# Expert slots: the first gathered rows ahead of the gate weights, and a last sum shared with GpSimd

## Chip, cores and metric

One core of one Trainium2 chip runs the whole kernel. The metric is the device time of one execution in microseconds (us). All arithmetic named here is float32 unless float16 is said.

## The reference, cut to what matters

x has 2 x 512 tokens of 128 values. Four steps follow one another, each with a residual addition: cross attention, a gated recurrent block, cross attention with 16 heads, and a mixture of 8 experts with top 2. Only the last touches the change:

```python
flat_x = layernorm(x).reshape(-1, 128)                  # 1024 tokens
gate = softmax(flat_x @ w_gate.T)                       # 8 experts
scores, idx = top_k(gate, 2)
cw = (one_hot(idx, 8) * scores[..., None]).sum(axis=1)
h = gelu(einsum('td,edh->teh', flat_x, W1) + b1)        # 128 -> 512
y = einsum('teh,ehd->ted', h, W2) + b2                  # 512 -> 128
x = x + einsum('ted,te->td', y, cw)
```

## The kernel before

The tokens stand as 2 halves (b = 0, 1) of 128 partitions x 4 tiles x 128 values. Each engine has a program of its own, written in order by hand; engines meet at semaphores only. `done(ins)` makes an engine wait for its own instruction before it sends the next.

The mixture computes only the chosen experts. The 2048 pairs (token, expert) are sorted by expert into 23 slots (SLOTS) of 128 rows; each slot holds rows of one expert. The order of the last stage:

GpSimd (POOL) fetches the rows of slot n into xg by an indirect DMA (L379), 12 slots ahead, and from then on one fetch and one scatter alternate: the outputs of slots 0 to 18 (BY_DMA = 19) go by indirect DMA (L388) to the DRAM tensor returned. When all 19 have landed (y_sent), SyncE reads returned back into back[:, k, 0] (k = 0, 1) and ScalarE's queue into back[:, k, 1]: four DMAs of 256 KB (L304, L553). The last four slots are added by TensorE instead: give_back multiplies y_out with a 0/1 matrix into two PSUM banks (SUM_BANKS) that second_biases filled first; summed counts the banks that are complete.

VectorE (DVE) does for a slot: normalize_slots (L1246, row minus mean times rstd), take_xgT (L1253, copy the transposed rows from PSUM), stage_w1 (L1241, copy the expert's W1 after reading the expert's number into a register by value_load), take_y (L1259, PSUM to y_out times the row's weight). TensorE (PE) does turn_slots (transpose, L563), product1 (8 passes of 128 columns), product2 (8 passes); ScalarE (ACT) the gelu between them (L547).

Ahead of the loop, VectorE also makes the gate weights: take_weights (softmax's sum, reciprocal and product L1174 to L1176, weigh L1178, both L1181, weight L1182), split_weights (L1186 to L1190, six small operations that each wait for the one before, the weight in three float16 pieces) and mark_parts (part_hot L1195). On TensorE turn_both transposes both, shares multiplies the parts into the order of the slots (16 products of 69 columns), read_weights (L1204) takes them from PSUM as row_weight, which take_y needs.

Before the change VectorE runs: stage_w1(0), take_weights, split_weights, normalize_slots(0), mark_parts, take_xgT(0), normalize_slots(1), stage_w1(1), normalize_slots(2), (3), read_weights, then the loop. TensorE runs: turn_slots(0), turn_slots(1), product1(0), turn_both, shares, turn_slots(2), product1(1), second_biases, turn_slots(3), product2(0), product1(2) and so on.

The end: VectorE adds each PSUM bank to x (L1291, two additions of 128x512), then for each half the two landed blocks (L1299, four more); the second addition of a half writes xn, and SyncE sends that half out (L308).

Of the kernel before, what the change touches and what calls it, by code (L numbers as in the profile page):

```python
# [8 lines left out]
ALU = mybir.AluOpType  # L9
# [4 lines left out]
B = 2  # L14
# [46 lines left out]
def two_layers(nc, i, out):  # L61

    ctx = ExitStack()
    with ctx:
# [193 lines left out]
        gexp_arg, gexp_ready, off_row_ready = sem("gexp_arg"), sem("gexp_ready"), sem("off_row_ready")  # L258
        first_added, row_by_act, normal_ready = sem("first_added"), sem("row_by_act"), sem("normal_ready")
        zeroed, token_in, token_ready, part_ready = sem("zeroed"), sem("token_in"), sem("token_ready"), sem("part_ready")  # L260
# [52 lines left out]
        def _(pool):  # L313
# [63 lines left out]
            for j in range(SLOTS + AHEAD):  # L377
                if j < SLOTS:
                    pool.indirect_dma_start(  # L379
                        out=xg[:, j, :], out_offset=None, in_=table,  # L380
                        in_offset=bass.IndirectOffsetOnAxis(ap=fetch[:, j:j + 1], axis=0)).then_inc(gather_in[j], 16)
                if AHEAD <= j < AHEAD + BY_DMA:
                    n = j - AHEAD
                    if n == 0:
                        pool.wait_ge(dest_ready, 1)
                        pool.wait_ge(zeroed, 16)
                    pool.wait_ge(y_ready, n + 1)
                    pool.indirect_dma_start(  # L388
                        out=returned, out_offset=bass.IndirectOffsetOnAxis(ap=dest[:, n:n + 1], axis=0),
                        in_=y_out[:, n, :], in_offset=None, bounds_check=TOP * B * S - 1,  # L390
                        oob_is_err=False).then_inc(y_sent, 16)


        @block.scalar
        def _(act):
# [142 lines left out]
            for n in range(SLOTS):  # L538
                if n == 1:
                    act.wait_ge(both_psum, 1)  # L540
                    copy(bothT[:, :], bank(3)[0:B * T * E, 0:P]).then_inc(bothT_ready, 1)
# [16 lines left out]
        def _(pe):  # L558
# [323 lines left out]
            turn_slots(0)  # L882
            turn_slots(1)
            for j in range(SLOTS + 1):
                if j < SLOTS:
                    product1(j)
                if j == 0:
                    turn_both()
                    shares()
                if j == 1:  # L890
                    second_biases()
                if j + 2 < SLOTS:
                    turn_slots(j + 2)
                if j >= 1:
                    product2(j - 1)
                if j - 2 >= BY_DMA:
                    give_back(j - 2)
# [4 lines left out]
        def _(dve):  # L902
# [267 lines left out]

            def take_weights():

                dve.wait_ge(gexp_ready, 1)
                done(v.tensor_reduce(g_small[:, 1], g_prob[:, :], X, ALU.add))  # L1174
                done(v.reciprocal(g_small[:, 2], g_small[:, 1]))
                done(v.tensor_tensor(g_prob[:, :], g_prob[:, :], wide(g_small[:, 2], E), ALU.mult))  # L1176
                for b in range(B):
                    last = v.tensor_tensor(weigh[:, b], picked[:, b],  # L1178
                                           g_prob[:, b].unsqueeze(1).to_broadcast([P, TOP, T, E]), ALU.mult)
                done(last)  # L1180
                v.tensor_tensor(both[:, :], weigh[:, :, 0], weigh[:, :, 1], ALU.add).then_inc(both_ready, 1)  # L1181
                done(v.tensor_reduce(weight[:, :], weigh[:, :], X, ALU.add))  # L1182

            def split_weights():

                done(v.tensor_tensor(part[:, 0, :], weight[:, :].rearrange("p b k t -> p (b k t)"), share, ALU.mult))  # L1186
                for c in range(PIECES):
# [75 lines left out]
            dve.wait_ge(w1_in, 16)  # L1263
            stage_w1(0)
            take_weights()
            split_weights()
            normalize_slots(0)
            mark_parts()
            take_xgT(0)
            normalize_slots(1)  # L1270
            stage_w1(1)
            for n in range(2, FIRST_ROWS):
                normalize_slots(n)
            read_weights()
            for j in range(SLOTS + 1):
                if j + 1 < SLOTS:
                    take_xgT(j + 1)
                if j + 2 < SLOTS:
                    stage_w1(j + 2)
                if j >= 1:  # L1280
                    take_y(j - 1)
# [6 lines left out]

            for b in range(B):
                dve.wait_ge(summed, b + 1)  # L1290
                v.tensor_tensor(x[:, b], by_tile(bank(SUM_BANKS[b])), x[:, b], ALU.add).then_inc(first_added, 1)  # L1291
            for b in range(B):
                for k in range(TOP):
                    dve.wait_ge(back_in[TOP * b + k], 16)
                    if k == 0:
                        dve.wait_ge(first_added, b + 1)
                    else:
                        dve.wait_ge(half_added, b + 1)
                    v.tensor_tensor((x, xn)[k][:, b], by_tile(back[:, k, b]), x[:, b], ALU.add).then_inc(  # L1299
                        (half_added, res_ready)[k], 1)  # L1300

# [92 lines left out]
```

## Time and profile before

| | us |
|---|---|
| median of 3 runs | 145.74 |
| the 3 runs | 145.35, 150.77, 145.74 |
| the profiled execution, its own time | 144.92 |
| its span (first to last recorded instruction) | 143.1 |
| busy PE, VectorE, ScalarE, GpSimd | 125.3, 94.6, 62.4, 70.7 |

All times of rows are microseconds from the start of the span. What lies around the span is 144.92 - 143.1 = 1.8 us. Two engines of the table can be busy at once; a TensorE that is busy is not one that runs at its peak.

### The profile page before, as it was taken

The numbers are of one execution on the slowest core, as the hardware profiler recorded it, in microseconds if no ns is written. First come the engines' busy times: TensorE is split into PE (matmuls) and PEld (weight loads), VectorE is DVE, ScalarE is ACT, GpSimd is POOL, SyncE is SP. The second block draws the span as 40 slices with busy tenths as digits, with TensorE's granted clock in tenths as the row PEclk, the third lists the DMA queues.
The fourth block names the chain that finished last, engine by engine and source line by source line (L and its number), as shares of the span: only waits on it lengthen the run. The fifth ranks groups of instructions, "written<-read, shape, count | busy, mean of one in ns | idle before, by whom it ended". The sixth has DMA issues, their size and how long they took to land.

```text
span 143.1 us, 3052 instructions
## 1 busy us (share of the span) xinstructions
PE 125.3 (88%) x900; PEld 100.7 (70%) x900; DVE 94.6 (66%) x308; ACT 62.4 (44%) x175; POOL 70.7 (49%) x83
## 2 busy tenths in 40 slices
PE   6998999999999998898771389999999999999930
PEld 2663897645777585786330376999999999999920
DVE  6697775625469999987777832666677776620082
ACT  1202244724627645468924033655556655543000
POOL 0142126000032775494967777877787877771000
PEclk9999999999999999999999779999999999999998
DMA  5999989991030000002202122111122222112603
GB/s 88 369 295 357 235 321 431 364 323 46 0 121 30 0 0 0 2 5 74 76 1 55 42 55 60 56 49 47 48 46 38 55 37 50 54 42 83 230 0 149
DMA packets 7680, 15.51 MB, mean 108 GB/s; under 512 B 1134, under 2 KB 4590, under 8 KB 7408
## 3 DMA queue, kind: packets, MB, share of 16 engines
q1 hardware_dynamic: 5312, 10.99, 22.5%
q0 software_dynamic: 1344, 2.58, 7.9%
q10 hardware_dynamic: 1008, 1.73, 3.8%
q8 instruction: 8, 0.13, 0.4%
q14 instruction: 8, 0.07, 0.1%
HBM read 12.15 MB, written 3.35 MB: 108 GB/s over the span
## 4 chain that ended last, share of the span: by engine, by line
PE 62%; DVE 19%; POOL 8%; issue 6%; DVEq 1%; ACT 0%; POOLq 0%
PE psum L560 58%; PE psum L563 5%; POOL row_hot L363 4%; POOL probs L351 2%; DVE small L1035 2%; DVEq L1238 1%; DVE stats L914 1%; DVE shifted L1042 1%; DVE rows L1299 1%; DVE small L1047 1%; DVE small L1051 1%; DVE v_band L951 1%; POOL rows L358 1%; POOL rows L330 1%; DVE xg L1246 1%
## 5 line engine op out<-in xcount | busy, mean ns | idle before, releaser
L547 ACT ACTIVATE hT<-psum,setup 128x128 f32<-128x128 f32 x92 | 26.2, 368 | 28.1 <-PE psum L560 28.1
L379 POOL DMA_INDIRECT xg<-table,fetch x23 | 22.8, 991 | 7.9 <-issue 5.8
L560 PE MATMUL psum<-xgT,w_now 128*128 128x128 f32 x184 | 25.4, 282 | 0.5 <-DVE xgT L1253 0.5
L560 PE MATMUL psum<-w,hT 128*128 x184 | 24.3, 275 | 0.0
L560 PEld LDWEIGHTS psum<-xgT,w_now 128*128 128x128 f32 x184 | 23.2, 198 | 0.9 <-DVE xgT L1253 0.9
L388 POOL DMA_INDIRECT returned<-y_out,dest x19 | 19.9, 1048 | 5.8 <-issue 4.6
L560 PEld LDWEIGHTS psum<-w,hT 128*128 128x128 f32 x184 | 22.4, 192 | 0.0
L1259 DVE TENSOR_SCALAR y_out<-psum,row_weight 128x128 f32<-128x128 f32 x23 | 8.1, 350 | 18.4 <-PE psum L560 18.2
L329 POOL TENSOR_SCALAR var_eps<-rows 128x4 f32<-128x4 f32 x7 | 1.8, 256 | 32.0 <-DVE rows L917 32.0
L560 PE MATMUL psum<-zeros 128*128 128x512 f16 x54 | 15.2, 424 | 1.2 <-DVE zeros L934 1.2
L1241 DVE COPY w_now<-w 128x512 f32 x23 | 10.0, 434 | 2.9 <-issue 2.3
L563 PE MATMUL psum<-setup,xg 128*128 128x128 f32 x23 | 6.6, 287 | 5.4 <-DVE xg L1246 5.4
L351 POOL TENSOR_TENSOR probs<-shifted,small 128x512 f32<-128x512 f32 x8 | 8.4, 1051 | 5.3 <-DVE small L1051 3.8
L560 PEld LDWEIGHTS psum<-val,probs1T 128*128 128x128 f32 x64 | 7.9, 190 | 4.0 <-ACT probs1T L403 4.0
L560 PE MATMUL psum<-val,probs1T 128*128 128x136 f32 x64 | 9.4, 290 | 1.4 <-ACT probs1T L403 1.4
L560 PE MATMUL psum<-key,xT 128*128 128x32 f32 (+1 forms) x32 | 10.0, 441 | 0.5 <-DVE bias L955 0.4
L560 PEld LDWEIGHTS psum<-zeros 128*128 128x128 f16 x54 | 5.5, 110 | 6.9 <-issue 2.2
L563 PEld LDWEIGHTS psum<-setup,xg 128*128 128x128 f32 x23 | 3.3, 144 | 6.8 <-DVE xg L1246 6.0
L1246 DVE TENSOR_SCALAR xg<-xg 128x128 f32<-128x128 f32 x23 | 8.1, 355 | 0.0
L403 ACT ACTIVATE probs1T<-psum 128x512 f32<-128x512 f32 x8 | 4.8, 597 | 7.6 <-PE psum L563 7.6
L560 PE MATMUL psum<-y_out,late 128*128 128x128 f32 x64 | 7.6, 275 | 0.0
L560 PE MATMUL psum<-xT,gate_T 128*128 128x512 f32 x16 | 7.5, 601 | 0.0
(174 smaller groups left out, 219.7 us busy)
## 6 DMA issues: line engine op xcount, KB each, us to landing
w<-in_w SPq DMA_DIRECT2D x2, 2048.0 KB, 11.8
returned<-nothing SPq DMA_DIRECT2D x1, 1024.0 KB, 10.6
table<-rows SPq DMA_DIRECT2D x2, 260.0 KB, 3.4
xT<-in_xT ACTq DMA_DIRECT2D x2, 256.0 KB, 5.6
late<-in_x SPq DMA_DIRECT2D x2, 256.0 KB, 5.1
gate_T<-in_gate_T ACTq DMA_DIRECT2D x1, 512.0 KB, 9.8
wq<-in_wq SPq DMA_DIRECT2D x1, 512.0 KB, 10.6
wo1T<-in_wo1T SPq DMA_DIRECT2D x1, 512.0 KB, 11.0
```

Of the source, the lines that this page charges most:

```text
L351: pool.tensor_tensor(probs1[:, t % 2], shifted1[:, t % 3], small1[:, 2, t % 3, :].unsqueeze(2).to_broadcast([P, H, J]), ALU.mult).then_inc ...
L363: last = pool.tensor_scalar(row_hot[:, b, k, t, :], minus_lane[:, :], minus_row[:, b, k, t:t + 1], value[:, b, k, t:t + 1], ALU.is_equal, ...
L379: pool.indirect_dma_start(out=xg[:, j, :], out_offset=None, in_=table, in_offset=bass.IndirectOffsetOnAxis(ap=fetch[:, j:j + 1], axis=0)). ...
L388: pool.indirect_dma_start(out=returned, out_offset=bass.IndirectOffsetOnAxis(ap=dest[:, n:n + 1], axis=0), in_=y_out[:, n, :], in_offset=N ...
L403: return nc.scalar.activation(o, x, ACT.Copy)
L547: nc.scalar.activation(hT[:, n % 3, c, :], bank((5, 7)[n % 2])[:, P * c:P * c + P], ACT.Gelu, bias=b1[:, bass.ds(which, 1), c]).then_inc(g ...
L560: return nc.tensor.matmul(o, lhsT, rhs, start=start, stop=stop, skip_group_check=True)
L563: return nc.tensor.transpose(o, x, ident[0:k, 0:k])
L1035: v.tensor_reduce(small1[:, 0, t % 3, :], bank(SCORE_BANKS[t % 4]).rearrange("p (h j) -> p h j", j=J), X, ALU.max).then_inc(max1_done, 1)
L1241: v.tensor_copy(w1_now[:, n % 3, :], w1[:, bass.ds(which[n], 1), :].rearrange("d e f -> d (e f)")).then_inc(w1_ready, 1)
L1246: v.tensor_scalar(xg[:, n, 0:D], xg[:, n, 0:D], xg[:, n, D:D + 1], xg[:, n, D + 1:D + 2], ALU.subtract, ALU.mult).then_inc(normal_ready, 1)
L1259: v.tensor_scalar(y_out[:, n, :], bank(n % 2)[:, 0:D], row_weight[:, n:n + 1], 1.0 / UNIT, ALU.mult, ALU.mult).then_inc(y_ready, 1)
```

## The change

On VectorE the first slots' operations are put between the parts of the gate weights' work, which is cut in smaller functions; on TensorE product1(0) stands ahead of turn_slots(1), and turn_both, shares and second_biases stand later; ScalarE's copy of bothT stands ahead of slot 2's gelu where it stood ahead of slot 1's. At the end GpSimd adds back[:, 1, 1] to back[:, 0, 1], VectorE does five additions in place of six (the last takes GpSimd's sum), and for half 0 the PSUM bank is added last. The new take_probs is L1173 to L1176, weigh_choice is L1178 and L1181 (weigh twice, both), take_weights keeps weight (L1182) and gets the first product of split_weights (L1186), and split_weights keeps its other five operations.

```diff
+            for k in range(TOP):
+                pool.wait_ge(back_in[TOP + k], 16)
+            pool.tensor_tensor(back[:, 0, 1], back[:, 0, 1], back[:, 1, 1], ALU.add).then_inc(pair_added, 1)
...
-                if n == 1:
+                if n == 2:
                     act.wait_ge(both_psum, 1)
                     copy(bothT[:, :], bank(3)[0:B * T * E, 0:P]).then_inc(bothT_ready, 1)
...
             turn_slots(0)
-            turn_slots(1)
             for j in range(SLOTS + 1):
                 if j < SLOTS:
                     product1(j)
-                if j == 0:
-                    turn_both()
-                    shares()
-                if j == 1:
-                    second_biases()
-                if j + 2 < SLOTS:
+                if j < 2:
+                    turn_slots(j + 1)
+                elif j + 2 < SLOTS:
                     turn_slots(j + 2)
                 if j >= 1:
                     product2(j - 1)
+                if j == 1:
+                    turn_both()
+                    shares()
+                    turn_slots(3)
+                if j == 2:
+                    second_biases()
...
             stage_w1(0)
+            take_probs()
+            normalize_slots(0)
+            weigh_choice()
+            take_xgT(0)
             take_weights()
-            split_weights()
-            normalize_slots(0)
-            mark_parts()
-            take_xgT(0)
             normalize_slots(1)
             stage_w1(1)
-            for n in range(2, FIRST_ROWS):
+            take_xgT(1)
+            split_weights()
+            normalize_slots(2)
+            stage_w1(2)
+            mark_parts()
+            for n in range(3, FIRST_ROWS):
                 normalize_slots(n)
-            read_weights()
             for j in range(SLOTS + 1):
-                if j + 1 < SLOTS:
+                if 1 <= j < SLOTS - 1:
                     take_xgT(j + 1)
-                if j + 2 < SLOTS:
+                if 1 <= j < SLOTS - 2:
                     stage_w1(j + 2)
+                if j == 1:
+                    read_weights()
...
-            for b in range(B):
-                dve.wait_ge(summed, b + 1)
-                v.tensor_tensor(x[:, b], by_tile(bank(SUM_BANKS[b])), x[:, b], ALU.add).then_inc(first_added, 1)
-            for b in range(B):
-                for k in range(TOP):
...
-                    v.tensor_tensor((x, xn)[k][:, b], by_tile(back[:, k, b]), x[:, b], ALU.add).then_inc(
-                        (half_added, res_ready)[k], 1)
+            for k in range(TOP):
+                dve.wait_ge(back_in[k], 16)
+                if k > 0:
+                    dve.wait_ge(half_added, k)
+                v.tensor_tensor(x[:, 0], by_tile(back[:, k, 0]), x[:, 0], ALU.add).then_inc(half_added, 1)
+            dve.wait_ge(half_added, TOP)
+            dve.wait_ge(summed, 1)
+            v.tensor_tensor(xn[:, 0], by_tile(bank(SUM_BANKS[0])), x[:, 0], ALU.add).then_inc(res_ready, 1)
+            dve.wait_ge(summed, 2)
+            v.tensor_tensor(x[:, 1], by_tile(bank(SUM_BANKS[1])), x[:, 1], ALU.add).then_inc(half_added, 1)
+            dve.wait_ge(half_added, TOP + 1)
+            dve.wait_ge(pair_added, 1)
+            v.tensor_tensor(xn[:, 1], by_tile(back[:, 0, 1]), x[:, 1], ALU.add).then_inc(res_ready, 1)
```

## Rows read from the trace of the kernel before

**Rows 1.** The page, chain that ended last, by engine.

```profile
PE 62%; DVE 19%; POOL 8%; issue 6%; DVEq 1%; ACT 0%; POOLq 0%
```

**Rows 2.** Stretches: length, busy PE, PEld, DVE, ACT, POOL; PEclk, DMA, GB/s.

```profile
81.20:84.40 3.20, 3.20 (x27) 2.97 (x27) 0.81 (x4) 0.89 (x4) 2.29 (x4) 0.57 0.21 44
...
126.00:137.20 11.20, 11.11 (x100) 10.92 (x98) 1.88 (x6) 2.28 (x8) 2.62 (x3) 1.00 0.31 111
```

**Rows 3.** Timeline, gate weights: start, us, engine, line, op, [idle before].

```profile
75.86 0.43 DVE L1241 COPY w_now<-w 128x512 f32 x1 [0.88 <-issue]
...
76.69 0.23 DVE L1176 TENSOR_TENSOR g_prob<-g_prob,g_small 128x64 f32<-128x64 f32 x1
...
79.06 0.34 DVE L1246 TENSOR_SCALAR xg<-xg 128x128 f32<-128x128 f32 x1
79.32 1.35 DVE L1195 TENSOR_TENSOR part_hot<-tile_hot,piece 128x1104 f16<-128x1104 f16 x1
...
79.46 0.33 PE L563 MATMUL psum<-setup,xg 128*128 128x128 f32 x1 [3.97 <-DVE xg L1246]
```

**Rows 4.** Timeline, first slots, from the first xgT to product1(2).

```profile
80.59 0.28 DVE L1253 COPY xgT<-psum 128x128 f32<-128x128 f32 x1
...
81.45 1.91 PE L560 MATMUL psum<-xgT,w_now 128*128 128x128 f32 x8
...
83.37 0.95 PE L560 MATMUL psum<-part_hot,row_hot 128*128 128x69 f16 x16
...
85.93 1.98 PE L560 MATMUL psum<-wo1T,bothT 64*128 64x512 f32 x4
...
88.90 1.06 PE L560 MATMUL psum<-xgT,w_now 128*128 128x128 f32 x8
```

**Rows 5.** Timeline, GpSimd's longest DMA, last fetch, last scatter; slot 22 normalized.

```profile
114.80 1.52 POOL L388 DMA_INDIRECT returned<-y_out,dest  x1 [0.30 <-DVE y_out L1259]
116.62 0.97 POOL L379 DMA_INDIRECT xg<-table,fetch  x1 [0.30 <-DVE y_out L1259]
...
122.01 0.34 DVE L1246 TENSOR_SCALAR xg<-xg 128x128 f32<-128x128 f32 x1
...
128.25 0.98 POOL L388 DMA_INDIRECT returned<-y_out,dest  x1 [0.30 <-issue]
```

**Rows 6.** Fetches of xg, issue to landing: slot 0 (74.06), then slot 22.

```profile
DMA to landing us min/median/max: 2.8/2.8/2.8
...
DMA to landing us min/median/max: 3.6/3.6/3.6
```

**Rows 7.** The four DMAs back: durations in ns, starts; then issue to landing.

```profile
L304 SPq DMA_DIRECT2D late<-returned x2: 339/386/434, 130.4 to 130.8; - x2
...
DMA to landing us min/median/max: 3.0/3.4/3.9
...
L553 ACTq DMA_DIRECT2D late<-returned x2: 353/404/455, 130.5 to 130.9; - x2
...
DMA to landing us min/median/max: 3.3/3.7/4.2
```

**Rows 8.** Timeline of VectorE's last additions.

```profile
137.15 0.69 DVE L1291 TENSOR_TENSOR rows<-psum,rows 128x512 f32<-128x512 f32 x1 [0.20 <-PE psum L560]
...
138.54 0.69 DVE L1299 TENSOR_TENSOR xn<-late,rows 128x512 f32<-128x512 f32 x1
139.15 0.69 DVE L1299 TENSOR_TENSOR rows<-late,rows 128x512 f32<-128x512 f32 x1
139.94 0.69 DVE L1299 TENSOR_TENSOR xn<-late,rows 128x512 f32<-128x512 f32 x1
```

**Rows 9.** Groups by line, GpSimd: count, busy us, mean ns, idle before.

```profile
L358 POOL TENSOR_TENSOR rows<-rows,bo 128x512 f32<-128x512 f32 x2 | 2.4, 1182 | 0.0
```

**Rows 10.** Timeline, GpSimd and VectorE both reading SBUF.

```profile
66.29 1.83 POOL L363 TENSOR_SCALAR row_hot<-minus_lane,minus_row,setup 128x128 f16<-128x128 f16 x2 [2.06 <-DVE minus_row L1121]
...
66.68 0.42 DVE L1104 TENSOR_TENSOR lead<-rows 128x256 f32<-128x256 f32 x1
```

More of the change, by code:

```diff
@@ L258, in two_layers @@
         gexp_arg, gexp_ready, off_row_ready = sem("gexp_arg"), sem("gexp_ready"), sem("off_row_ready")
-        first_added, row_by_act, normal_ready = sem("first_added"), sem("row_by_act"), sem("normal_ready")
+        pair_added, row_by_act, normal_ready = sem("pair_added"), sem("row_by_act"), sem("normal_ready")
         zeroed, token_in, token_ready, part_ready = sem("zeroed"), sem("token_in"), sem("token_ready"), sem("part_ready")
@@ L1169, in shift_logits, with take_probs @@
                 v.tensor_tensor(g_shift[:, :], g_shift[:, :], wide(moments[:, :, :, 1], E), ALU.mult).then_inc(gexp_arg, 1)
-            def take_weights():
+            def take_probs():
                 dve.wait_ge(gexp_ready, 1)
@@ L1176, in take_weights, with weigh_choice @@
                 done(v.tensor_tensor(g_prob[:, :], g_prob[:, :], wide(g_small[:, 2], E), ALU.mult))
+            def weigh_choice():
                 for b in range(B):
@@ L1181, in take_weights @@
                 v.tensor_tensor(both[:, :], weigh[:, :, 0], weigh[:, :, 1], ALU.add).then_inc(both_ready, 1)
+            def take_weights():
                 done(v.tensor_reduce(weight[:, :], weigh[:, :], X, ALU.add))
+                done(v.tensor_tensor(part[:, 0, :], weight[:, :].rearrange("p b k t -> p (b k t)"), share, ALU.mult))
             def split_weights():
-                done(v.tensor_tensor(part[:, 0, :], weight[:, :].rearrange("p b k t -> p (b k t)"), share, ALU.mult))
                 for c in range(PIECES):
@@ L1287, in _ @@
                     mark_tokens(TOKENS_AT.index(j))
-            for b in range(B):
-                dve.wait_ge(summed, b + 1)
-                v.tensor_tensor(x[:, b], by_tile(bank(SUM_BANKS[b])), x[:, b], ALU.add).then_inc(first_added, 1)
-            for b in range(B):
-                for k in range(TOP):
[L1294 to L1298, printed above, removed]
-                    v.tensor_tensor((x, xn)[k][:, b], by_tile(back[:, k, b]), x[:, b], ALU.add).then_inc(
-                        (half_added, res_ready)[k], 1)
+            for k in range(TOP):
[11 more added lines that the diff above has]
+            v.tensor_tensor(xn[:, 1], by_tile(back[:, 0, 1]), x[:, 1], ALU.add).then_inc(res_ready, 1)
 NAMES = ["x", "xT", "setup0", "setup1", "setup2", "gate_T", "wq1", "wk1", "wv1", "wo1T", "wo1", "bo1", "w1", "w2", "b2", "token"]
```

## The prediction

> **What bounds the kernel now.** I read the page's chain first: TensorE carries 62% of it, VectorE 19% [rows 1]. That says which engines can matter, not where. The change touches two places, so I read those two stretches in the timeline, and between them ask the stretches table whether TensorE has slack through which a gain could be lost. From 126.0 to 137.2 TensorE is busy 11.11 of 11.20 us at the full granted clock [rows 2]: what the slots gain at the front arrives undiminished at the PSUM banks of the end. The reader should see three clocks running side by side at the end:
> - TensorE: the second bank is complete at 137.15, and VectorE starts on it with 0.20 idle ahead [rows 8].
> - GpSimd: its last scatter starts at 128.25 [rows 5]. The four DMAs that read back what was scattered are issued from 130.4 to 130.9 and land at 130.4 + 3.0 = 133.4, 130.5 + 3.3 = 133.8, 130.8 + 3.9 = 134.7 and 130.9 + 4.2 = 135.1 [rows 7]. GpSimd waits 0.30 us, its own hand-over, ahead of every DMA of these rows [rows 5], so it is full, and TensorE's pace does not set it.
> - VectorE: behind 137.15 it does that addition and four of 128x512, the last from 139.94 to 140.63 [rows 8]; 143.1 - 140.63 = 2.47 us for the last output DMA follow.
>
> Today the last two clocks are apart by 2 us: all blocks lie in SBUF at 135.1, VectorE first touches them behind the bank.
>
> **The change, the end.** Removed from behind the second bank: before there are five additions (137.15 to 140.63), after there are two. The two for half 0's blocks go ahead of the banks, the one that joins the two blocks of half 1 goes to GpSimd. If TensorE did not move at all: second bank added at 137.15; the next depends on it. A dependent addition starts 139.94 - 139.15 = 0.79 behind the one before, an independent one 139.15 - 138.54 = 0.61 [rows 8]. So the last starts at 137.94, ends at 138.63, and the gain of this part alone is 140.63 - 138.63 = 2.0 us.
>
> If TensorE is earlier, VectorE's own chain decides: block 0 of half 0 from 133.5, block 1 cannot start before its landing at 134.7, say 134.75; half 0's bank at 134.75 + 0.79 = 135.54; half 1's bank 0.61 later, 136.15; the last 0.79 later, 136.94 to 137.63. The gain is then 140.63 - 137.63 = 3.0 us. The point between the two cases: the second bank must be ready by 136.15, that is 137.15 - 136.15 = 1.0 us earlier than now. Anything beyond 1.0 us is worth nothing, since the blocks' landing takes over.
>
> GpSimd's addition is new there. Its nearest row of that shape with two inputs is 1.18 us [rows 9]. It can start at 135.1 plus a hand-over, and is done near 136.4; it is wanted at 136.94. It has 136.94 - 135.1 = 1.84 us, so the cover is some 0.5 us. Bounds: 0 if it fits, up to what it exceeds 1.84; with a first-use cost of 0.3 (its usual hand-over twice) it still fits. I take 0. It is queued behind GpSimd's last scatter, which started at 128.25, and nothing is queued behind it; only VectorE's last addition waits for it.
>
> The two engines overlap for 0.35 us (block 1's addition runs 134.75 to 135.44, GpSimd from 135.1). In the one place where I can see such a pair, VectorE's subtraction of two SBUF inputs starts at 66.68 and takes 0.42 while GpSimd's pair of operations runs from 66.29 to 68.12 [rows 10]: it neither waited for GpSimd nor was stretched much. The Trainium skill (SBUF — State Buffer, section "SBUF: two separate sides") says otherwise: a VectorE instruction with two SBUF inputs and a GpSimd one that reads SBUF lock each other out for a whole instruction, whoever is first. By that rule, as the trace disagrees with it, I make it a rival with a small chance, below.
>
> **The change, the front.** Between g_prob at 76.69 and the normalize of slot 0 at 79.06 stand eleven small operations, so 2.37 / 11 = 0.215 each [rows 3]. Slot 0's rows have landed at 74.06 + 2.8 = 76.86 [rows 6], so they lie waiting for 2.2 us. After:
> - normalize 0 at 76.95 instead of 79.06. It frees the engine after 0.26 (79.32 - 79.06). Three small operations (weigh twice, both) 0.65: 77.86. The transpose starts 0.40 behind the normalize's start and takes 0.33 [rows 3], done at 77.68, hidden. xgT(0) 77.86 to 78.14 (0.28, [rows 4]); it was at 80.59, behind part_hot (1.35, [rows 3]). product1(0) starts at 78.2 instead of 81.45.
> - weight and part: 2 x 0.215; normalize 1 at 78.55. stage_w1(1) follows: its value_load showed 0.88 idle where the sequencer had been held by a wait [rows 3], and 0 where a long operation hid it. I take the whole 0.88 as upper bound: 79.4 + 0.43 = 79.85. xgT(1) to 80.1, product1(1) at 80.15.
> - the other five of split_weights 1.08, to 81.15; normalize 2; stage_w1(2) with the same bound ends at 82.45; part_hot to 83.75.
> - TensorE meanwhile: product1(1) to 81.1, transpose 2 at 81.6, product2(0) to 82.8, turn_both, then it waits for part_hot; shares 83.8 to 84.75 (0.95 for 16), transpose 3, product1(2) at 85.0 instead of 88.90 [rows 4].
> - what was ahead of product1(2) and is now behind it: product2(0) is not (done), second_biases is, 1.98 for 4 [rows 4]. A slot's product1, transpose and product2 take 1.9 (product1 0.9, since eight passes of 1.06 overlap the next group's). So slot 3's product1 starts at 85.0 + 1.9 + 1.95 = 88.85, where it started at 88.90 + 1.9 = 90.8. TensorE is 1.95 us earlier.
> With no value_load exposed, 2 x 0.4 less at most on VectorE and 0.4 less on TensorE: 2.35. The low end: the granted clock. In 81.2 to 84.4 the mean was 0.57 [rows 2], so product1(0), 1.91 instead of 1.06 [rows 4], ran at 1.2 GHz after TensorE had stood idle for 3.97 us and did one transpose [rows 3]. After the change it idles less than 2 us there. If it falls all the same at the same moment, product1(1) and product2(0) take 0.9 us more each, of which the wait for part_hot (82.95 to 83.8) hides 0.85: 1.95 - 0.95 = 1.0 us earlier. So 1.0 to 2.35, and all of it at or above the 1.0 that the end can use.
>
> Moved waits: no DMA issue is moved. ScalarE's copy of bothT stands one gelu later; TensorE wants it at 86.9, it is long done. read_weights waits for shares (84.75), and take_y(0) is behind it; TensorE's product2(2) wants that bank some 3 us later. GpSimd's fetches are not moved, so rows could be late for an earlier TensorE: the last fetch lands at 116.62 + 3.6 = 120.2, and slot 22 was normalized at 122.01 [rows 5, 6]. At 122.01 - 1.95 = 120.06 it waits 0.15 us, two slots ahead of its transpose. No cost.
>
> **Sum.** Profiled execution: 144.92 - 3.0 = 141.9 us. The profiled execution is the lowest of what is shown: two of the three runs, 145.35 and 145.74, average 145.5, the third (150.77) is apart. A run of that sort would read 145.5 - 3.0 = 142.5, and that is my number. Two per cent, which is what a measurement of this kernel tells from no change, is 2.9 us: the forecast stands on the edge of it.
>
> **Rivals.**
> - *The front gives nothing* (value_load, a clock that stays low longer, TensorE under 1.0 us earlier). Then the end alone: between 2.0 and 3.0, at worst 145.5 - 2.0 = 143.5. Against it: three separate waits of TensorE shrink. Chance 0.10.
> - *GpSimd and VectorE exclude each other* (the rule named above, with the blocks landing in the other order, which are only 0.35 us apart). GpSimd then starts first, block 1's addition waits for it, to 134.75 + 1.18 + 0.1 = 136.0 rather than 134.75: the end is 1.3 us later, gain 1.7, 143.8. If GpSimd takes much longer than 1.18 it gives the same sort of time. Against: rows 10. Chance 0.12.
> - *GpSimd's chain of DMAs moves.* It is now what the end waits for, so each 0.1 us on it is 0.1 us of time. Its DMAs take 0.97, but 1.52 where they met a long VectorE operation [rows 5]; the meetings fall elsewhere now. Two of them lost or won: 2 x 0.55 = 1.1 us at most, 0.4 likely. On the good side 145.5 - 3.5 = 142.0 or below: chance 0.12.
> - *The same chain, worse, so slower than before*: if the earlier VectorE meets GpSimd's fetches in the dense first stretch. From a last scatter 3.0 us later on, the gain is gone; that takes six DMAs of 42 going from 0.97 to 1.52. With ten, 5.5 us, the time is 145.5 + 2.5 = 148. Against: the total of VectorE's work is the same. Chance 0.03.
> - The forecast: 0.63.
>
> **Numbers.** The forecast's own spread is 0.4 us each way, and the two ways to read the base (144.92, 145.74) put 141.9 and 142.7. About half of it is beyond 2.9 us. Faster by over 2%: 0.63 x 0.63 + 0.12 = 0.52; slower by over 2%: 0.02; within: 0.46. The range takes in the end alone and the rival of 1.7 us gain: 141.4 to 144.0.
>
> **What would show it.** Right: product1(0) near 78.2 and product1(3) near 88.9 in the timeline; the second bank's addition right behind half 0's, with the bank waiting for VectorE and not the reverse; last addition 136.9 to 137.6; GpSimd's addition 1.1 to 1.3 us, ended ahead of it. Wrong: idle ahead of the last addition with GpSimd as releaser; the bank still released by TensorE; a last scatter that does not start at 128.25.

## The result and the profile after

| | before | after |
|---|---|---|
| median of the timed runs, us | 145.73 | 144.42 |
| ratio of after to before | | 0.990 (0.9875 to 0.992) |
| profiled execution, own time, us | 144.92 | 144.42 |
| its span, us | 143.1 | 142.5 |

The forecast was 142.5 us, 3.0 us less; the kernel gained 1.3 us by the medians. The range (141.4 to 144.0) did not hold it. The sign was right, the size was less than half. Medians are of all runs; since a few executions of every kernel are longer (150.77 us above), ratios compare on both sides only the runs within 1.5% of the kernel's quickest, and the one profile that was so long (149.76 us, the kernel before with thirty small products) is left out of the table of profiles.

The front first, as timeline of the changed kernel (start, us, engine, line, operation), against [rows 3, 4]. Its first fetch starts at 74.47 and not 74.06, a shift that was there before the first changed instruction (the granted clock of this execution was 0.66 from 10 to 12 us and 0.50 from 12 to 14, where the kernel before had 1.00); take 0.4 off each time.

```profile
77.47 0.35 DVE L1258 TENSOR_SCALAR xg<-xg 128x128 f32<-128x128 f32 x1
...
78.27 0.28 DVE L1265 COPY xgT<-psum 128x128 f32<-128x128 f32 x1
...
78.60 1.83 PE L564 MATMUL psum<-xgT,w_now 128*128 128x128 f32 x8 [0.40 <-DVE xgT L1265]
...
81.03 1.76 PE L564 MATMUL psum<-xgT,w_now 128*128 128x128 f32 x8 [0.38 <-DVE xgT L1265]
...
83.06 1.30 DVE L1207 TENSOR_TENSOR part_hot<-tile_hot,piece 128x1104 f16<-128x1104 f16 x1
83.57 1.61 POOL L379 DMA_INDIRECT xg<-table,fetch  x1 [0.30 <-issue]
...
87.42 1.98 PE L564 MATMUL psum<-wo1T,bothT 64*128 64x512 f32 x4
...
89.33 1.16 PE L564 MATMUL psum<-xgT,w_now 128*128 128x128 f32 x8
```

product1(0) starts at 78.6 - 0.4 = 78.2, as forecast; product1(3) at 89.33 - 0.4 = 88.9 (forecast 88.85, before 90.80). The two ends of the sum came out; what lies between was less exact. product1(1) started at 81.03 - 0.4 = 80.6 (forecast 80.15) and took 1.76 us instead of the 0.95 of the sum, at a granted clock of 0.63; both losses fell into TensorE's wait for part_hot, where the sum had a wait too. New beside it: a fetch of GpSimd that met part_hot and took 1.61 in place of 0.94.

Now the end, the chain that ended last in the changed kernel. Here each line is start, us, what; DMA is from issue to landing.

```profile
129.40 2.17 DMA returned<-y_out,dest
131.57 0.02 issue
131.59 0.34 SPq L304
131.93 0.04 issue
131.97 4.96 DMA late<-returned
136.93 0.02 issue
136.95 0.70 DVE rows L1311
137.65 0.02 issue
137.68 0.69 DVE xn L1314
138.37 0.61 DVE rows L1316
138.98 0.02 issue
139.00 0.69 DVE xn L1319
```

Before, the same stretch of the chain was TensorE up to the second bank [rows 8]. Now it is the last scatter, the second read, and four additions. That is the switch the prediction described, but each link came late: the scatter starts at 129.40 instead of 128.25 [rows 5], the second read takes 4.96 instead of 3.9 [rows 7], so VectorE goes on at 136.95 and not at 134.75. In the timeline, TensorE is done early and GpSimd's addition hides:

```profile
132.23 3.74 PE L564 MATMUL psum<-y_out,late 128*128 128x128 f32 x32
...
134.63 0.69 DVE L1311 TENSOR_TENSOR rows<-late,rows 128x512 f32<-128x512 f32 x1 [1.85 <-DMA late<-returned]
136.95 0.69 DVE L1311 TENSOR_TENSOR rows<-late,rows 128x512 f32<-128x512 f32 x1 [1.63 <-DMA late<-returned]
137.28 1.48 POOL L395 TENSOR_TENSOR late<-late 128x512 f32<-128x512 f32 x1 [6.90 <-DMA late<-returned]
```

Both banks are complete at 132.23 + 3.74 = 135.97, a full us ahead of the second landing. Two things stand out and are what the experiments go after: what delayed the landings, and that both bank additions now stand behind the landing.

### The profile page after: what moved, and what is told of

Its sections match the earlier page's. It is cut to its first block, busy times and chain, and to the rows that moved or that the text cites. A ratio compares the mean times of both kernels' runs of the same rounds, so it can differ in the third digit from the quotient of the medians.

```text
span 142.5 us, 3054 instructions
## 1 busy us (share of the span) xinstructions
PE 126.7 (89%) x900; PEld 101.2 (71%) x900; DVE 94.5 (66%) x307; ACT 62.3 (44%) x175; POOL 72.9 (51%) x84
## 4 chain that ended last, share of the span: by engine, by line
PE 51%; DVE 16%; POOL 13%; DMA 10%; issue 7%; SPq 1%; DVEq 0%; POOLq 0%
PE psum L564 46%; POOL returned L388 5%; PE psum L567 4%; POOL row_hot L363 4%; DMA late<-returned 3%; DMA late<-in_x 3%; POOL probs L351 2%; DVE small L1041 2%; DMA xg<-table,fetch 2%; DMA returned<-y_out,dest 2%; DVE stats L920 1%; DVE shifted L1048 1%; DVE small L1053 1%; DVE small L1057 1%; DVE v_band L957 1%
## 5 line engine op out<-in xcount | busy, mean ns | idle before, releaser
L379 POOL DMA_INDIRECT xg<-table,fetch x23 | 23.4, 1018 | 7.9 <-issue 5.5
L564 PE MATMUL psum<-xgT,w_now 128*128 128x128 f32 x184 | 26.1, 288 | 0.9 <-DVE xgT L1265 0.8
L564 PE MATMUL psum<-zeros 128*128 128x512 f16 x54 | 15.9, 438 | 1.2 <-DVE zeros L940 1.2
L1258 DVE TENSOR_SCALAR xg<-xg 128x128 f32<-128x128 f32 x23 | 8.6, 376 | 1.2 <-DMA xg<-table,fetch 0.9
L564 PEld LDWEIGHTS psum<-y_out,late 128*128 128x128 f32 x64 | 7.4, 192 | 0.0
```

The lines of the kernel that those rows point to most:

```text
L379: pool.indirect_dma_start(out=xg[:, j, :], out_offset=None, in_=table, in_offset=bass.IndirectOffsetOnAxis(ap=fetch[:, j:j + 1], axis=0)). ...
L564: return nc.tensor.matmul(o, lhsT, rhs, start=start, stop=stop, skip_group_check=True)
L1258: v.tensor_scalar(xg[:, n, 0:D], xg[:, n, 0:D], xg[:, n, D:D + 1], xg[:, n, D + 1:D + 2], ALU.subtract, ALU.mult).then_inc(normal_ready, 1)
```

## The experiments

The ratio is to the kernel before, run beside it on the same chip; the four groups below ran on four chips. "Both" is the changed kernel.

**First group: the parts, one by one.**

*Both, once more.*

> The changed kernel again, beside the others. Theory A (what the end waits for is GpSimd's DMA chain and the landing of the four blocks, both later than forecast): the ratio comes back near 0.990, the last scatter starts 0.7 us or more later, counted from the first fetch, than the 54.2 us of before, and the second pair of blocks lands 4.8 to 5.3 us behind its issue. Rival B (the late landing and the 0.4 us lost before the change's first line were chance of one execution): this profile shows 54.2 us and 3.9 to 4.2 us, and a ratio near 0.985.

Measured: 144.36 us, ratio 0.989 (0.9865 to 0.992). The last scatter started 129.18 - 74.69 = 54.5 us behind the first fetch. This time the reads were quick and the scatter slow:

```profile
129.18 2.96 DMA returned<-y_out,dest
...
132.54 3.95 DMA late<-returned
```

From the scatter's issue to the second landing: 7.3 us; in the first profile of both 7.5 (129.40 to 136.93); before 128.25 to 134.7, 6.5. So about the same us is lost in either link, and rival B (chance of one execution) does not hold for the landing. The 54.5 us speaks against part of theory A: the long fetch of the first profile is an occasional loss.

*The end alone.* The kernel before, with the diff's GpSimd addition and VectorE's last five additions, and nothing of the front.

> Before plus the change of the end alone. Theory A: TensorE stays where it was, the second bank sets the end, the gain is the forecast's 2.0 us, ratio 0.986, which is no worse than both parts together; GpSimd's chain from first fetch to last scatter is the old 54.2 us. Rival C (the gain of both comes mostly from the front): ratio above 0.993.

Measured: 143.95 us, ratio 0.987 (0.983 to 0.992). Nearly the forecast's 2.0 us for this part alone, and not less than both together.

*The front alone.* The changed kernel with the end of before.

> The change of the front alone, the end as before. TensorE ends 1.2 to 1.6 us earlier relative to the first fetch. Theory A: the second bank is no longer followed at once by landed blocks; the banks are added while the blocks land, then four additions 0.79 and 0.61 apart from the landing at about 136.9 or earlier: gain 0.3 to 1.3 us, ratio 0.991 to 0.998, with the same stretched GpSimd chain as in both. Rival C: 0.990 or lower.

Measured: 143.45 us, ratio 0.985 (0.982 to 0.989): a larger gain than theory A's 0.991 to 0.998, as rival C had it, and than both by the medians, though the intervals overlap. Its last additions:

```profile
134.11 0.69 DVE L1306 TENSOR_TENSOR rows<-psum,rows 128x512 f32<-128x512 f32 x1 [2.33 <-PE psum L561]
135.00 0.69 DVE L1306 TENSOR_TENSOR rows<-psum,rows 128x512 f32<-128x512 f32 x1 [0.20 <-PE psum L561]
135.61 0.68 DVE L1314 TENSOR_TENSOR rows<-late,rows 128x512 f32<-128x512 f32 x1
136.75 0.69 DVE L1314 TENSOR_TENSOR xn<-late,rows 128x512 f32<-128x512 f32 x1 [0.46 <-DMA late<-returned]
137.36 0.69 DVE L1314 TENSOR_TENSOR rows<-late,rows 128x512 f32<-128x512 f32 x1
...
138.15 0.69 DVE L1314 TENSOR_TENSOR xn<-late,rows 128x512 f32<-128x512 f32 x1
```

With TensorE early, the old order adds the banks while the blocks are on their way, and only three additions (136.75 to 138.84, 2.1 us) follow the second landing. The new order has four there (136.95 to 139.69, 2.7 us), though GpSimd takes one over. The two parts of the change do not add. With both, the landing is the bound, and by these rows the new order is the better one only while TensorE is late; with the end alone, TensorE's second bank still set the end (its addition at 138.40 started right behind TensorE's last product).

*Both, without GpSimd's addition.*

```diff
-            pool.tensor_tensor(back[:, 0, 1], back[:, 0, 1], back[:, 1, 1], ALU.add).then_inc(pair_added, 1)
...
+            for k in range(TOP):
+                dve.wait_ge(half_added, TOP + 1 + k)
+                dve.wait_ge(back_in[TOP + k], 16)
+                v.tensor_tensor((x, xn)[k][:, 1], by_tile(back[:, k, 1]), x[:, 1], ALU.add).then_inc(
+                    (half_added, res_ready)[k], 1)
```

> Both parts, but VectorE adds both blocks of half 1 itself and GpSimd adds nothing: one addition more behind the bank. Theory A (GpSimd's addition hides behind the chain): 0.8 us slower than both parts, ratio 0.995. Rival D (GpSimd's addition and VectorE's exclude each other and cost what they save): 0.3 us or less between this and both parts.

Measured: 144.18 us, ratio 0.987 (0.984 to 0.991). Not slower than both, so theory A's 0.8 us did not show. Its profile had the long fetch again, at its worst (2.08 us, begun at 82.28, just behind part_hot at 82.25), and its last scatter 55.7 us behind the first fetch. The question is taken up again in the third group.

**Second group: what delays the landings, and a better order.**

Queue q8 carries one packet of 0.02 MB every 9 to 14 us. In the slice from 131 to 132 of both it is there; the columns are packets, MB and the share of 16 engines' time:

```profile
q0 software_dynamic: 25, 0.02, 9.1%
q8 instruction: 1, 0.02, 7.8%
```

7.8% of 16 engines over 1 us is 1.25 us of one DMA engine (the row counts the whole packet, also where it runs past the slice). Theory F, named in the expectations, is that this packet costs the end about 1 us where it falls into the last scatter or the reads, since these are spread over the engines and land only when the slowest share has. In the first profile of before the packet came at 134.4, when the reads were all but done.

*The kernel before, profiled once more.*

> The kernel before, profiled once more. If its first profile (144.92 us, 0.8 us under the median of its timed runs) was a quick one: this one reads 145.3 to 145.9 us, and its chain differs from the first in a nameable place. In the first, the second read of returned landed 3.9 us behind its issue and the last scatter 2.2 us behind its own; the one 16 KB packet of queue q8 (TensorE's instruction fetch, by its rhythm of one per 10 to 12 us) came at 134, behind the reads. Theory F (that packet, met by the chain, costs it about 1 us) expects 3.9 and 2.2 again as long as the packet comes behind 133.5.

Measured: 145.75 us, ratio 0.999 (0.997 to 1.002). The profiled execution took 145.66. Its first fetch starts at 74.46, not 74.06, so a shift of that size comes with the execution, without the change. The packet came at 133.4, while the reads (issued at 131.1) ran, and the second read took 5.4 us; nobody waited for it, as the second bank came at 137.8. So the packet can fall into the reads in the kernel before too, but the reads are off its path there.

*Both, with the instruction fetch moved.*

```diff
-            stay_busy(WARM_UP)
+            stay_busy(6)
+            for _ in range(30):
+                mm(bank(1)[0:32, 0:32], zeros[:, 0:32], zeros[:, 0:32])
```

> Both parts of the change; of TensorE's ten warm-up products at the very start four (128x512) are replaced by thirty of 32x32, which moves every later boundary of its instruction stream by 60 less 8 instructions, some 2.5 us earlier in time. Theory F (in both, front alone and without GpSimd's addition the fetch packet fell between 129 and 132 and took one DMA engine for 0.9 us, on which the last scatter or a read back had a share): the packet comes at 127 to 129, the time from the last scatter's issue to the landing of the second read is 6.2 to 6.6 us instead of 7.3 to 7.7, the time 1 us less than both, ratio 0.982 to 0.984. Rival G (the reads are slow because TensorE, being earlier, reads SBUF at that moment): 7.3 to 7.7 us again, ratio 0.989.

Measured: 142.85 us, ratio 0.981 (0.977 to 0.985). The packet came at 127.6, and the chain reads

```profile
128.35 2.17 DMA returned<-y_out,dest
...
130.92 4.42 DMA late<-returned
```

which is 7.0 us from issue to landing, between the two expectations, as the read took 4.4 here with no packet near it, and not 3.9. The ratio came out slightly better than theory F's 0.982 to 0.984, which lies within its interval. Rival G (TensorE's reading of SBUF slows the reads) finds no support: the second reads of both, once more, and of the front alone took 3.95 and 4.02 us with the same early TensorE.

*The banks first, then the pair of blocks that lands first.* The front alone with its two last loops exchanged:

```diff
-            for b in range(B):
-                for k in range(TOP):
+            for k in range(TOP):
+                for b in range(B):
                     dve.wait_ge(back_in[TOP * b + k], 16)
```

> The front of the change; at the end VectorE adds both PSUM banks first, then the two blocks that land first (one of each half), then the two that land last; GpSimd adds nothing. Behind the second landing two additions are left instead of four. Theory A: against both 1.2 to 1.7 us less, ratio 0.978 to 0.981; against the front alone 0.6 us less. Rival E (an execution's spread hides any order): 0.985 to 0.989.

Measured: 143.0 us, ratio 0.981 (0.977 to 0.986). Behind the second landing stand two additions, 1.28 us. It gained so much although its last scatter was hit hardest of all, the packet having come 1.6 us behind its issue:

```profile
128.23 3.85 DMA returned<-y_out,dest
...
132.47 4.42 DMA late<-returned
```

*The same order with the moved fetch.* The edit of the warm-up as above.

> The same order of additions with the moved instruction fetch. Theories A and F add: 1 us less than with the old place of the fetch, ratio 0.971 to 0.975, unless the second bank (135.0 in the front alone) then sets the end: the additions of the two banks and of two blocks fill VectorE until about 137.6, so of the 1 us perhaps 0.5 is left: ratio 0.974 to 0.978.

Measured: 142.29 us, ratio 0.976 (0.972 to 0.980), inside the second of the two expectations. Last scatter 2.2 us, second read 4.4; in this profile the granted clock was 0.50 from 78 to 84 and the second bank, added at 135.88, set the end.

**Third group: controls.**

*The thinner warm-up, with the fetch left in its place* (6 large and 4 small products).

> Control for the moved instruction fetch: both parts of the change, the same four warm-up products (128x512) taken out at the start, but four small ones put in and not thirty, so that the boundaries of TensorE's instruction stream stay where they are in both. Theory F: the q8 packet comes at 129 to 132 again and the time is that of both, ratio 0.987 to 0.991. Rival H (the thinner warm-up itself brought the gain): 0.981 to 0.984.

Measured: median 144.96 us of six. One of them took 142.57, the other five 144.75 to 145.70; no ratio is given for so uneven a set. The median is 0.5 to 0.8 us above the medians of both, so neither expectation held. The profile (packet at 131.8, second read 5.0 us) agrees with theory F, but its first fetch starts at 75.42, 1 us late, so that this control mixes two losses and decides little.

*The kernel before, with the moved fetch.*

> The kernel before with the thirty small warm-up products that move the fetch. Theory F: there the reads back are not on the path (the second bank is), so an earlier landing is worth nothing: ratio 0.998 to 1.002, though the second read lands 4.4 us or less behind its issue. Rival H: 0.990 to 0.994.

Measured: 145.36 us, ratio 0.997 (0.995 to 0.999). So 0.3 us (by the medians) to 0.4 us (by the ratio) come from the changed warm-up itself. That fits the start of the first fetch: 73.5 to 74.0 in the profiles with thirty small products, 73.8 to 74.7 in those with ten large ones. Neither expectation was right in full: theory F's 1.000 lies outside the interval, rival H's share is 0.4 us and not its 0.9 to 1.5.

*Both with the moved fetch, without GpSimd's addition.*

> Both parts with the moved fetch, but VectorE adds both blocks of half 1 and GpSimd adds nothing. Against the same with GpSimd's addition (ratio 0.9808): theory A, one addition of 0.72 to 0.79 more behind the second landing, less what GpSimd's part adds elsewhere (the span went on 2.8 us behind the last addition there and 2.45 us without it): 0.4 to 0.8 us slower, ratio 0.984 to 0.986. Rival D (it costs what it saves): 0.981.

Measured: 143.07 us, ratio 0.981 (0.977 to 0.986), against 0.981 with it on another chip: what rival D said. In the profiles, VectorE is done 135.32 to 138.79, 3.5 us, behind the second landing in place of 2.7: GpSimd's share saves 0.7 us there. But the span goes on 2.5 us behind the last addition without it and 2.8 with it. What is left is 0.4 us at most, and the timed runs do not show it. The cause of the 0.3 us stays open.

*Banks first, fetch moved, and sixteen zero products in place of ten ahead of the first slot* (WARM_FETCH).

> The order with both banks first, the moved fetch, and six more zero products (16 for 10) into the 2.4 us in which TensorE stands idle ahead of the first slot. In the last profile of this order the granted clock was 0.50 from 78 to 84 and the second bank came at 135.88, so that TensorE set the end again. If the clock stays at 1.00 there, the bank comes near 134.9 and the landed blocks set the end: 0.3 to 0.8 us less, ratio 0.970 to 0.974. Rival (the clock falls or not by chance, whatever stands there): 0.975.

Measured: 141.88 us, ratio 0.975 (0.972 to 0.978), the best of all and no more than level with the same without the six products (0.976). The granted clock fell to 0.50 from 80 to 82 all the same and was 0.74 in the 2 us behind. The second bank was added at 134.28, 1.6 us earlier than in the profile before this one, and still set the end: VectorE's five additions from there on stand back to back. Since the time hardly moved, this run does not tell whether filling the gap helps.

**Fourth group: the fetch of instructions moved, on one chip.**

*Both.*

> Both parts as changed, on the chip and in the rounds of the next two. Theory F: the q8 packet at 129 to 132, 7.3 us or more from the last scatter's issue to the second landing, ratio 0.987 to 0.991.

Measured: 144.13 us, ratio 0.987 (0.9845 to 0.990), single runs 142.53 to 145.94. The profiled execution was the quickest of them: its packet came at 130.0, 1.7 us behind the last scatter's issue. The scatter took 2.17 us and the second read 4.18, so 6.8 us and not the expected 7.3. In the first profile of both the packet stood at nearly the same place (1.8 us behind) and the second read took 4.96. What differs is how long the packet lasted and how long SyncE's second DMA instruction took. First both, then this profile (source view of L304: min/mean/max in ns, starts):

```profile
L304 SPq DMA_DIRECT2D late<-returned x2: 340/640/941, 131.6 to 132.0; - x2
L304 SPq DMA_DIRECT2D late<-returned x2: 340/472/603, 130.5 to 130.9; - x2
```

Undisturbed, the second takes 0.43 us [rows 7]. In all four profiles whose packet runs into it (these two, without GpSimd's addition 0.70, the control 1.26) it ends 0.4 us behind the end of the packet, which lasted 1.25, 0.98, 1.04 and 1.33 us. So the packet does act on the reads there, by holding their issue 0.2 to 0.8 us. With only one profile of the ten runs, what made the others longer is not shown.

*Both with thirty small products.*

> Both parts with thirty small warm-up products for four large ones. Theory F: the packet at 126 to 128.5, 6.4 to 7.0 us, ratio 0.979 to 0.984, and 0.9 us or more under the kernel beside it. Rival (the earlier difference lay between two chips): within 0.3 us of it.

Measured: 142.54 us, ratio 0.980 (0.978 to 0.982), single runs 142.43 to 142.98, all within 0.6 us where those of both spread over 3.4. Its packet comes at 127.0, the last scatter starts at 128.16.

*Both with fifteen small products.*

> Both parts with fifteen small products for four large ones: the same thinner warm-up, but the packet moved by about 1 us, to 129 or 130, where the last scatter is under way (it is issued at about 129.3 and lands 2.2 us later undisturbed). Theory F: the last scatter lands 2.9 to 3.9 us behind its issue and the time is that of both, ratio 0.987 to 0.991. Rival H (the thinner warm-up brought the gain): 0.979 to 0.984.

Measured: 144.14 us, ratio 0.989 (0.985 to 0.9925). The time is that of both, but not by the expected route. In its profile the packet came at 128.6, ahead of the last scatter (129.90), which took 2.17 us; its first fetch started at 75.48, 1.7 us behind that of thirty products, and the whole difference lies there. As a control for the fetch it failed. In this profile and in that of the other control the delay arises early, far from the change: TensorE's first product of keys with x starts at 10.48 and 10.12, where it starts at 8.5 to 9.3 in the three profiles of both. Its cause stays open.

**The fetch, over all profiles.** Time from the last scatter's issue to the packet (the lower edge of the slice of 0.2 us in which it starts, so up to 0.2 too early), and what the two links took:

| profile | packet behind scatter's issue | last scatter | second read |
|---|---|---|---|
| fifteen / thirty small products, banks first with either (5 profiles) | -1.3 to -0.7 | 2.17 to 2.20 | 4.4 to 4.5 |
| thirty, no GpSimd addition | 0.1 | 2.5 | 4.3 |
| both, second | 0.8 | 3.0 | 3.9 |
| front alone | 1.1 | 3.3 | 4.0 |
| banks first | 1.6 | 3.9 | 4.4 |
| both, third | 1.7 | 2.2 | 4.2 |
| both, first; without GpSimd's addition; control | 1.8 to 1.9 | 2.2 | 4.8 to 5.0 |
| before, second | 4.5 | 2.2 | 5.4 |
| before, first | 6.2 | 2.2 | 3.9 |
| the end alone | 6.6 | 2.2 | 3.0 |

Where the packet meets the scatter, the scatter lands 2.1 to 2.4 us behind the packet's start: the later the packet, the later the landing, up to 3.9 us for 2.2. Where it comes a little later, the issue of the second read is held. Where it comes in the middle of the reads, the read itself is late (5.4). Where it meets neither, both links keep their 2.2 and 3.9 to 4.5. Two things in the table are not the packet's: in the end alone ScalarE's queue sent its reads 1.3 us behind SyncE's, since they stand behind its last gelu, and SyncE's had the engines to themselves; and why an undisturbed second read takes 4.4 us in one profile and 3.9 in another (different chips among them) stays open.

## Why the forecast missed

**TensorE's gain at the front: right in size.** product1(0) and product1(3) came within 0.1 us of the sum, product1(1) 0.5 us late; that this was swallowed by the wait for part_hot is what the sum's low end had described for a low clock. Second bank 137.15 - 135.97 = 1.2 us earlier, 1.6 counted from the first fetch. So the 1.9 us did not arrive undiminished, as the prediction had it; where the 0.3 went stays open. The 1.6 is above the 1.0 that the end could use, and cost nothing.

**The bound that takes over: right.** The four additions behind the landing took 139.69 - 136.95 = 2.74 us; forecast 137.63 - 134.75 = 2.88.

**GpSimd's addition: it fitted, as forecast, but with half the cover.** 1.27 to 1.52 us in eight profiles against 1.18 [rows 9]; it ended before the last addition could start in each, by 0.2 us where VectorE did not wait for TensorE (cover forecast: 0.5). The two engines did exclude each other, against what the prediction took from [rows 10]. In the first profile of both GpSimd's addition starts at 137.28, while VectorE's addition of the landed block (two SBUF inputs) runs to 136.95 + 0.69 = 137.64, and it ends at 138.76, 1.12 us behind that. In the six other profiles in which the two overlap (by 0.19 to 0.40 us) it ends 1.11 to 1.13 us behind VectorE's addition as well, whatever the overlap: it waited for VectorE and then took the same time. The rival's loss did not come, since the blocks landed in the order of [rows 7] and GpSimd was the one that waited. The row that I weighed against the rule was the wrong one. In the trace of the changed kernel VectorE's comparison of two SBUF tiles stands beside GpSimd's multiplication of two tiles:

```profile
60.92 2.24 POOL L351 TENSOR_TENSOR probs<-shifted,small 128x512 f32<-128x512 f32 x2 [0.51 <-DVE small L1057]
...
61.82 0.42 DVE L1110 TENSOR_TENSOR lead<-rows 128x256 f32<-128x256 f32 x1
62.28 1.15 DVE L1112 TENSOR_TENSOR ahead_of<-lead,setup 128x256 f32<-128x256 f32 x1
```

The same instruction takes 0.48 us at its second place (67.55). Here 1.15: it ends at 63.43, 0.27 behind the end of GpSimd's operation at 63.16. The first of the two, which reads one tile twice, was not held, and [rows 10] show just that form. The Trainium skill (SBUF — State Buffer, "SBUF: two separate sides") has the lock between a VectorE instruction with two SBUF inputs and a GpSimd one; by this row and by the seven profiles above the traces agree with it for two different tiles.

**The landing, the step that failed.** The prediction took the landing at 134.7 for given: "it is full, and TensorE's pace does not set it", "no DMA issue is moved". The landing came at 136.93. Its own sign of being wrong, a last scatter that does not start at 128.25, came too (129.40). In the first profile of both the 2.2 us between the forecast 134.75 and 136.95 come out as: 0.4 a later first fetch (the execution's), 0.7 a longer chain of GpSimd's DMAs (54.93 instead of 54.19, nearly all of it the one fetch of 1.61 us that met part_hot), 1.1 the second read (4.96 instead of 3.9). The second of these was in the list of rivals, at 0.55 a meeting worked out from [rows 5]; the first and third were not. Of the 1.1, 0.5 us are the held issue (0.94 instead of 0.43); the rest is not the packet's as far as is shown, since reads with no packet near them took up to 4.5 us too.

One DMA that is in no line of the program is moved by the change: TensorE's instruction fetch. In the two profiles of before it came at 133.4 and 134.4, in the profiles of both at 130.0 to 131.2, where the last scatter or the reads' issue can meet it. But the second profile of before shows it in the reads already, with 5.4 us for the second one. So the change did not bring the loss into being; it made the landing what the end waits for, and with that the loss began to count.

Behind the last addition the span went on for 142.5 - 139.69 = 2.8 us instead of the 2.47 of the sum: 0.3 us more, whose cause is open.

What of the packet's part is shown: with the packet ahead of the last scatter, on one chip and in the same rounds, the ratio went from 0.987 to 0.980, some 1.0 us (fourth group). Of that, 0.4 us are the warm-up's own (the kernel before, 0.997). The rest, some 0.6 us, I put down to a packet that in both sometimes hits and sometimes not; that is argued, not shown, as other things (the start of the first fetch, the long fetch) vary between executions of both as well.

That q8 is TensorE's is inferred from two things. With 52 instructions more in TensorE's stream (30 products and their weight loads, less 4) and nothing else changed, the packet came 53.3 and 53.7 us behind the first fetch of rows instead of 55.3 to 56.7 (with 22 more, 53.1). And the count of TensorE's products at the packet stays while the place in the work moves. First both, then both with thirty small products, from the start of the span to the packet (the busy columns begin with PE and PEld, x is their count):

```profile
0.00:131.20 131.20, 121.97 (x859) 96.62 (x860) 90.78 (x301) 62.33 (x175) 71.44 (x83) 0.97 0.35 106
0.00:127.60 127.60, 119.18 (x863) 93.35 (x864) 90.14 (x300) 61.42 (x171) 69.75 (x82) 0.99 0.36 108
```

With ten products at the start and the new front it is 854 to 861 in seven profiles, with thirty small ones 856 to 868 in five, though 26 of these are additional. The controls that should have kept the warm-up and left the packet in place both came with a late first fetch, so the packet's worth in time stands on the table and on the fourth group's first pair, not on a control that changes the packet's place alone.

**The base.** The sum was made against an execution of 144.92 us. The second profile of before took 145.66, with 0.4 us of it ahead of the first fetch and its clock low for longer (0.50 from 80 to 84 and 0.61 to 86, where the first had 0.63, 0.52 and 1.00). Putting 0.6 of the 0.8 us on top was right for the number; but the row values of that quick profile (3.9 us for the second read) were taken as the kernel's.

**The order of the last additions: not seen.** The prediction worked out the new order for an early and a late TensorE, and the old order for the late one alone. The old order with an early TensorE would have shown that the banks are free there: landing + three additions. That is 0.65 us less than the new one, by the front alone, and two additions are possible, 1.28 us.

## What to carry over

When an edit makes a DMA's landing the bound, work out the old code against the new bound as well: additions that used to wait can be the ones to do first, and work that needs only the early inputs belongs ahead of the last landing. Two edits that shorten the same path do not add once another bound takes over (0.987 and 0.985 alone, 0.987 to 0.990 together). And once the end hangs on a DMA, look in the DMA rows for packets of the instruction queues near it: by these runs their place follows the instruction count and the pace of an engine that has nothing to do with the transfer.

## What the runs showed of the hardware

One instruction packet of 16 KB (0.02 MB in the rows) takes 0.9 to 1.5 us (its share times 16). Where it fell into the last scatter, this landed 0.3 to 1.7 us later than its 2.2; where it fell onto the issue of the second read, the issue took 0.60 to 1.26 us instead of 0.43; where it fell into the reads, the second took 5.4 us. The Trainium skill (Runtime: NRT & Kernel Launch, "Instruction fetch mechanics") says that a sequencer fetches its next 16 KiB block, 256 instructions, by a DMA queue of its own while it runs the current one, and calls the cost mostly hidden. The packets' size and rhythm here agree: between two packets the first trace of both has 251 recorded instructions of TensorE and its sequencer on average. The cost here is another transfer's, and it is not hidden where the end waits for that transfer.

GpSimd's indirect DMA took 1.61 us (twice) or 2.08 us (once) instead of 0.94 where VectorE's part_hot had started 0.51 or 0.03 us before. All three end 0.8 us behind part_hot's end. In ten other profiles of the new front the DMA also starts 0.02 or 0.03 us behind part_hot and takes 0.94 or 0.95, with part_hot at 1.36 or 1.37 in place of 1.30. That looks as if whoever is first goes through and the other one waits, and as if, at 0.03 us, which of the two is first can fall either way: once in eleven profiles it cost 1.1 us on a chain that the end hangs on.
